# A two-batch macaron block (FFN, differential attention, FFN): one set of transposes for each layer norm, one pass of statistics, tile-wise load and store

### What is the reference?

```python
x = x + 0.5 * ffn(layernorm(x))     # router picks 4 of 16 heads, full attention of 64 wide heads, output 256 -> 1024
x = x + attn(layernorm(x))          # 8 pairs of 64 wide heads, causal, rotary, softmax1 - lam * softmax2
x = x + 0.5 * ffn(layernorm(x))
# ffn:  dist = softmax(mean over tokens of (x @ Wr + br)); the top 4 heads get gates;
#       q, k, v = gated projections; out = softmax(q k^T / 8) v; out @ Wo + bo
# attn: q, k = rotary(rmsnorm(x @ Wq.T)), rotary(rmsnorm(x @ Wk.T)); v = x @ Wv.T
#       out = (softmax(q1 k1^T / 8) - lam * softmax(q2 k2^T / 8)) v
#       out = layernorm(out) over the 128 features of a pair * (1 - lambda_init); out @ Wproj.T
```

### Which lines change?

Each of the four calls of `_ln_transposes` from a block that skips its norm is removed; the ones inside `_ln_finish` stay. The statistics after the loop over query blocks are removed; the ones inside the loop stay. Loading of x goes by tile, with the layer norm's sums of a tile behind its load; y is stored by tile in the output loop of the second FFN. The first FFN now goes through `emit_ffn`, which issues the loads of the query and key weights together, behind a wait for TensorE. The layer norm's stores rotate over four buffers instead of two. One wait in the attention core moves ahead of another.

```diff
+    def emit_load_ln(self, b, prev_stores=None):
+        P = self
+        xv = self.x_io.rearrange("(b t p) f -> b t p f", b=NB, p=128)
+        for tt in range(NT):
+            if prev_stores is not None and prev_stores.get(tt) is not None:
+                P.wait("sp", prev_stores[tt][0], prev_stores[tt][1])
+            ld = P.dma("sp", self.x_tile(tt), xv[b, tt])
+            P.wait("dve", ld[0], ld[1])
+            P.wait("act", ld[0], ld[1])
+            self._ln_tile(tt, with_router=True)
+        self._ln_finish(with_router=True)
...
@@ _ln_finish
-        st_ms = [None, None]
+        st_ms = [None, None, None, None]
+        slots4 = (self.qk_bf[:, 0:D], self.pt[:, 0:D], self.pt[:, 1024:2048],
+                  self.vprod[:, 0:D])
         for tt in range(NT):
             xt = self.x_tile(tt)
-            slot = (self.qk_bf if tt % 2 == 0 else self.pt)[:, 0:D]
-            if st_ms[tt % 2] is not None:
-                P.wait("dve", st_ms[tt % 2][0], st_ms[tt % 2][1])
+            slot = slots4[tt % 4]
+            if st_ms[tt % 4] is not None:
+                P.wait("dve", st_ms[tt % 4][0], st_ms[tt % 4][1])
...
@@ emit_ffn_out, in the loop over tiles
+            if fuse_store:
+                P.wait("sp", self.DVE, self.DVE.n)
+                yv = self.y_io.rearrange("(b t p) f -> b t p f", b=NB, p=128)
+                self.ystore_ms[tt] = P.dma("sp", yv[b, tt], self.x_tile(tt))
...
@@ emit_ffn
         if not skip_ln:
             self.barrier()
-        if skip_ln:
-            self._ln_transposes()
-        else:
             self.emit_ln(b, with_router=True, tag=f"ffn{ci}_{b}")
         if wq_prefetched:
+            P.wait("gps", self.PE, self.PE.n)
             P.dma("gps", self.big_b[:, 0:NC * D].rearrange("p (c f) -> p c f", f=D),
                   self.w["ffn_wkT"].rearrange("(c p) f -> p c f", p=128))
...
         else:
+            P.wait("gps", self.PE, self.PE.n)
             P.dma("gps", self.big_b[:, 0:NC * D].rearrange("p (c f) -> p c f", f=D),
                   self.w["ffn_wqT"].rearrange("(c p) f -> p c f", p=128))
...
@@ emit_attn_core, behind the loop over query blocks
-            st = self.stats
-            for qt in range(NT):
-                zraw = self.zstrip[:, 2048 + qt * 128: 2048 + (qt + 1) * 128]
-                P.dve(lambda e, zraw=zraw: e.bn_stats(st[:, 136:142], zraw))
-                P.dve(lambda e, qt=qt: e.bn_aggr(st[:, 192 + 2 * qt:194 + 2 * qt], st[:, 136:142]))
             dv = self.DVE.n
             P.wait("act", self.DVE, dv)
...
@@ emit_attn
-        if skip_ln:
-            self._ln_transposes()
-        else:
+        if not skip_ln:
             self.barrier()
             self.emit_ln(b, with_router=False, tag=f"attn_{b}")
...
@@ emit_all
+            for b in range(NB):
+                prev = dict(self.ystore_ms) if b > 0 else None
+                self.ystore_ms = {}
+                self.emit_load_ln(b, prev_stores=prev)
+                self._prefetch_attn_w = True
+                self.emit_ffn(b, 0, skip_ln=True, next_ln="plain")
+                self._prefetch_attn_w = False
+                self._prefetch_ffn_w = True
+                self.emit_attn(b, skip_ln=True, next_ln="router", w_prefetched=True)
+                self._prefetch_ffn_w = False
+                self.emit_ffn(b, 1, skip_ln=True, wq_prefetched=True, fuse_store=True)
+            self.barrier()
+            return
```

More of the change, by code:

```diff
@@ L360, in _ln_finish @@
             P.wait("act", self.DVE, self.DVE.n)
-            st_ms[tt % 2] = P.dma("act", self.lnx_d.rearrange("(t p) f -> t p f", p=128)[tt], slot)
+            st_ms[tt % 4] = P.dma("act", self.lnx_d.rearrange("(t p) f -> t p f", p=128)[tt], slot)
         self._ln_transposes()
@@ L645, in emit_ffn_attn, with emit_ffn_out @@
         self.tap(f"zffn_{b}_{ci}", self.zstrip[:, :])
-    def emit_ffn_out(self, b, ci, fuse_ln=None):
+    def emit_ffn_out(self, b, ci, fuse_ln=None, fuse_store=False):
         P = self
@@ L693, in emit_ffn_out, with emit_ffn @@
                 self._ln_tile(tt, with_router=(fuse_ln == "router"))
+            if fuse_store:
+                P.wait("sp", self.DVE, self.DVE.n)
+                yv = self.y_io.rearrange("(b t p) f -> b t p f", b=NB, p=128)
+                self.ystore_ms[tt] = P.dma("sp", yv[b, tt], self.x_tile(tt))
         if fuse_ln is not None:
             self._ln_finish(with_router=(fuse_ln == "router"))
-    def emit_ffn(self, b, ci, skip_ln=False, next_ln=None, wq_prefetched=False):
+    def emit_ffn(self, b, ci, skip_ln=False, next_ln=None, wq_prefetched=False,
+                 fuse_store=False):
         P = self
@@ L736, in emit_ffn @@
         P.wait("pe", self.DVE, self.DVE.n)
-        self.emit_ffn_out(b, ci, fuse_ln=next_ln)
+        self.emit_ffn_out(b, ci, fuse_ln=next_ln, fuse_store=fuse_store)
         self.barrier()
@@ L955, in emit_exp @@
                     P.wait("act", self.PE, av_ms.get(("pt", g % 4), 0))
-                    av = P.act(lambda e, pw=pw, g=g: e.activation(
+                    P.act(lambda e, pw=pw, g=g: e.activation(
                         out=self.big_b[:, (g % 4) * 1024:(g % 4) * 1024 + 1024],
@@ L959, in emit_exp @@
                     exp_ms[g % 2] = self.ACT.n
-                    return (av, av)
+                    return self.ACT.n
                 def emit_av(g, act_ms):
                     kts = (2 * g, 2 * g + 1)
+                    P.wait("pe", self.ACT, act_ms)
                     if oput[0] == 0:
@@ L966, in emit_av @@
                     for hi in range(2):
-                        P.wait("pe", self.ACT, act_ms[hi])
                         ob = obs[hi]
@@ L1108, in emit_all @@
         self.emit_setup()
+        self.ystore_ms = {}
+        if phases >= 99:
+            for b in range(NB):
+                prev = dict(self.ystore_ms) if b > 0 else None
+                self.ystore_ms = {}
+                self.emit_load_ln(b, prev_stores=prev)
[8 more added lines that the diff above has]
+            return
         for b in range(NB):
@@ L1140, in emit_all @@
                 self.barrier()
-                self._prefetch_attn_w = (phases >= 7)
-                self.emit_ffn_out(b, 0, fuse_ln=("plain" if phases >= 7 else None))
-                self._prefetch_attn_w = False
+                self.emit_ffn_out(b, 0)
                 self.barrier()
[L1145 to L1152, removed]
             self.emit_store_y(b)
-            if phases < 99:
-                break
+            break
         self.barrier()
```

### What does the profiler show before the change?

How to read it: one execution, slowest core, us unless ns; L and a number is a source line. 1 busy time by engine, 2 the same in 40 slices (tenths; PEclk the granted TensorE clock), 3 DMA queues, 4 the chain that set the end, 5 groups by cost and what they waited for, 6 DMA issues and landing times.

```text
span 4747.0 us, 58373 instructions; the slowest of 8 cores (4674.5 to 4747.0 us)
## 1 busy us (share of the span) xinstructions
PE 2595.9 (55%) x18326; PEld 1264.4 (27%) x18326; DVE 1569.7 (33%) x3885; ACT 1467.0 (31%) x1602; POOL 331.6 (7%) x258
## 2 busy tenths in 40 slices
PE   2367526366556447177623775363754655462775
PEld 0134102133333222044101341121332333211441
DVE  3121236523443434121231213365334344341212
ACT  1017313305445421017210173132153444310271
POOL 0000006600000000000000000065000000000000
PEclk9575558776667768575556755676776676685755
DMA  4310340040010130600243103401301001306002
GB/s 113 69 19 1 58 108 33 36 100 19 19 36 19 23 59 29 113 1 1 54 150 67 19 1 58 109 36 45 87 19 35 20 19 23 58 36 106 1 2 93
DMA packets 421275, 224.72 MB, mean 47 GB/s; under 512 B 358230, under 2 KB 366678, under 8 KB 420978
## 3 DMA queue, kind: packets, MB, share of 16 engines
q1 hardware_dynamic: 214610, 109.55, 8.7%
q10 hardware_dynamic: 180224, 67.13, 6.3%
q0 software_dynamic: 26144, 44.31, 5.9%
HBM read 114.20 MB, written 79.76 MB: 41 GB/s over the span
## 4 chain that ended last, share of the span: by engine, by line
PE 36%; DVE 20%; ACT 16%; DMA 10%; issue 9%; ACTq 6%; SPq 2%; DVEq 1%; POOL 0%; POOLq 0%
ACT big_b L956 8%; ACT big_b L594 6%; ACTq L202 5%; PE pw L977 5%; PE pw L936 4%; PE pw L614 3%; PE pw L676 3%; PE pw L525 3%; PE pw L792 2%; PE pw L1068 2%; PE pw L582 2%; PE pw L479 2%; PE pw L352 2%; PE pw L350 2%; DVE zstrip L1037 2%
## 5 line engine op out<-in xcount | busy, mean ns | idle before, releaser
L956 ACT ACTIVATE big_b<-pw,c 128x1024 bf16<-128x1024 f32 x576 | 641.2, 1113 | 684.0 <-PE pw L945 432.9
L977 PE MATMUL pw<-vstrips,big_b 128*128 128x129 bf16 x4352 | 448.5, 261 | 571.9 <-ACT big_b L956 458.3
L594 ACT ACTIVATE big_b<-pw 128x1024 bf16<-128x1024 f32 x512 | 523.8, 1023 | 728.9 <-PE pw L582 702.8
L977 PEld LDWEIGHTS pw<-vstrips,big_b 128*128 128x128 bf16 x4352 | 340.1, 117 | 708.7 <-issue 706.4
L769 PE MATMUL pw<-big_b,reg_a 128*128 128x512 bf16 x1024 | 281.9, 443 | 307.5 <-DMA reg_a<-lnx_d 166.8
L614 PE MATMUL pw<-vstrips,big_b 128*128 128x65 bf16 x4096 | 307.2, 240 | 156.6 <-ACT big_b L594 95.6
L936 PE MATMUL pw<-qk_strm 64*128 64x256 bf16 x2304 | 330.7, 339 | 33.4 <-DMA vstrips<-vhat_d 32.2
L614 PEld LDWEIGHTS pw<-vstrips,big_b 128*128 128x128 bf16 x4096 | 237.4, 125 | 359.8 <-issue 359.8
L582 PE MATMUL pw<-qk_strm 64*128 64x256 bf16 x2048 | 297.4, 403 | 6.7 <-issue 5.2
L317 ACT ACTIVATE scr<-x_res 128x1024 f32<-128x1024 f32 x96 | 101.5, 1057 | 482.1 <-DVE stats L315 377.2
L350 PE MATMUL pw<-scr,c 128*1 128x512 f32 x128 | 89.9, 792 | 280.8 <-DVE qk_bf L348 216.5
(11 more groups left out here) (174 smaller groups left out, 2879.7 us busy)
## 6 DMA issues: line engine op xcount, KB each, us to landing
x_res<-x SPq DMA_DIRECT2D x2, 8192.0 KB
y<-x_res SPq DMA_DIRECT2D x2, 8192.0 KB
lnx_d<-qk_bf ACTq DMA_DIRECT2D x48, 256.0 KB, 2.0
lnx_d<-pt ACTq DMA_DIRECT2D x48, 256.0 KB, 2.1
vstrips<-vhat_d SPq DMA_DIRECT2D x16, 516.0 KB
big_b<-ffn_wkT POOLq DMA_DIRECT2D x4, 2048.0 KB, 16.7
big_b<-ffn_wvT POOLq DMA_DIRECT2D x4, 2048.0 KB, 22.0
zhat_d<-zstrip SPq DMA_DIRECT2D x16, 512.0 KB
```

Of the source, the lines that this page charges most:

```text
L594: P.act(lambda e, pw=pw, g=g: e.activation(out=self.big_b[:, (g % 4) * 1024:(g % 4) * 1024 + 1024], in_=pw[:, 0:1024], func=AF.Exp, scale= ...
L956: av = P.act(lambda e, pw=pw, g=g: e.activation(out=self.big_b[:, (g % 4) * 1024:(g % 4) * 1024 + 1024], in_=pw[:, 0:1024], func=AF.Exp, s ...
L977: vst=vst, first=first, last=last: e.matmul(ob[:, qi * 129:(qi + 1) * 129], self.big_b[:, (g % 4) * 1024 + hi * 512 + ki * 256 + qi * 128: ...
```

### How long did it take before?

| what | before |
|---|---|
| time, median of 2 runs | 4775.86 us (4750.22 to 4801.49) |
| profiled execution, its own time | 4748.57 us |
| its span on the slowest core | 4747.0 us (cores 4674.5 to 4747.0) |
| mean granted TensorE clock, by core | 0.659 to 0.670 of full speed |
| TensorE busy | 2595.9 us (55%) |
| VectorE busy | 1569.7 us (33%) |
| ScalarE busy | 1467.0 us (31%) |
| chain that ended last | TensorE 36%, VectorE 20%, ScalarE 16%, DMA 10%, issue 9%, ScalarE's queue 6% |

### What was expected?

Serial tails, one engine or transfer working while TensorE stands still, were taken as the bound. Terms 175 + 47 + 70 + 48 + 48 + 18 + 10 = 416 us took 4748.6 to about 4333 us; with tails 4345 us, range 4270 to 4430.

### Faster or slower?

Change in run time: -9.5%.

The kernel takes 4295.1 us (median of 11 runs), the kernel before 4760.5 us (median of 10). The ratio is 0.9053, with a 95% interval of 0.9017 to 0.9089; the ratios, unlike the medians, leave out runs in which one die was held at a lower clock. The profiled execution took 4322.6 us, with a span of 4321.1 us on its slowest core, which had the lowest granted clock of the eight (0.659, against up to 0.684 on the others). The forecast was 4345 us, 4270 to 4430 us.

What follows compares the result with a forecast made beforehand.

Steps and rivals of the forecast that it cites:

- VectorE's second pass over the attention statistics: End of each of 16 head pairs: 177 us busy and idle, ahead of rescale and store; removal saves 175 us.
- The second sets of transposes: Sets removed after the first FFN and after attention, in both batches: saves 47 us and 70 us.
- The mis-sized term: Behind attention: two weight loads at 16.0 us each leave about 32 us of loading, with the router beside it.
- The load of x and the store of y: Start and end of each sequence: store saves 48 us; load beside statistics saves 40 us, setup some 8 us.
- The rest: Four buffers for the layer norm's stores save 18 us; earlier key weights in the first FFN save 10 us.
- the forecast collision of transposes and weight loads: First FFN: early key weights save 16 us but slow the transposes, leaving 5 us net, twice.
- The way to a slower kernel: Whole kernel: denser work holds TensorE's clock at 0.50, adding 547 us, to about 4890 us; chance of slower 0.01.
- A further 12 us added for tails: Whole kernel: a little added for tails, from about 4333 us to the predicted 4345 us.

### Why was the prediction right?

The mechanism was right: serial pieces of work, beside which TensorE stood still, went off the path, and the kernel lost nearly their whole length. The forecast was 4345 us; the kernel takes 4295 us against 4760 us, a ratio of 0.905. By the ratio the whole gain is 450 us (0.0947 of the 4747 us of the profiled execution before), and the pieces below are set against that.

**The main cause: VectorE's second pass over the attention statistics, at the end of each of 16 head pairs.** It was forecast at 175 us, from 177 us of busy time and gaps. With that pass put back alone the kernel was 193 us slower, 43% of the gain. The chain shows why: last statistics in the loop, then this pass, ScalarE's scale, the rescale, the store, and only after the store VectorE's first work on the next pair, each waiting for the one before; for 11 us of the pass TensorE executed nothing. That it is mainly the place that costs was shown by putting the same 512 instructions and 122 us of busy time inside the loop, where VectorE otherwise waits for TensorE: 47 us. In the kernels as they stand the distance from one pair's store to the next fell from 86.9 to 76.4 us, 169 us for 16 pairs, a little less than forecast. The put-back kernel shows more than that because its pairs take 88.3 us, longer than those of the kernel before with the same pass.

**The second sets of transposes** were forecast at 117 us: 47 us behind the first FFN and 70 us behind attention. Put back alone they cost 135 us. The traces say which half was too small. Behind the FFN the sets of 24.3 and 22.5 us went, as forecast. Behind attention the stretch from the first transpose to the first weight fold went from 93.5 to 51.4 us and from 92.7 to 52.1 us, 83 us in both sequences. The mis-sized term was the loading that remains: two weight loads were taken as twice 16 us, the time of one load alone, and put at 35 us with the router. Together they land in 23 us, as the first fold starts 24 us after the last transpose.

**The load of x and the store of y** were forecast at 96 us and cost 92 us when put back whole. The store's 25 us vanish but for a tail of 2.6 us, and the 22 us of statistics now run beside the load.

**The rest** was forecast at 28 us, 18 for four buffers and 10 for the first FFN. With the three large pieces put back together the kernel took 0.9953 of the time before, which leaves 22 us for the rest. The near hit is in part luck: in that kernel a pair of the attention core took 88.4 us against 86.9 us before, 24 us lost in 16 pairs that the forecast put at nothing, while the other stages gained some 45 us. Of these some 29 us lie in the loops that end in a layer norm, where VectorE's wait for its stores fell from 19.7 to 0.9 us, and some 15 us in the first FFN. There the forecast collision of transposes and weight loads is in the trace of the changed kernel: 47 us for a set that took 22 us before, gained back by the earlier key weights (from the first transpose to the projections 122.5 us before and 116.6 us after in the first sequence, 118.5 and 108.0 us in the second).

**The way to a slower kernel**, a clock held at 0.50 throughout by denser work, did not come: over seven pairs of the attention core TensorE had a granted clock of 0.69 before and 0.71 after, in the mean over both sequences and all eight cores. It gave nothing back either: TensorE took 330.8 us for that work before and 331.6 us after. Only with the pass put back into the changed kernel did the clock fall to 0.66, and TensorE took 341.8 us.

The total was 34 us short of the measured gain (416 against 450 us). Put back one by one, the statistics and the transposes were 18 us above their terms each, the load and store 4 us and the rest 6 us below, and 8 us come from adding differences that are known to about 20 us each. But the 18 us of the statistics are not seen between the two kernels as they stand, where that stage gained 169 us; they belong with the 24 us that the rest lost in the same stage. So the forecast was short in the transposes behind attention and in the smaller pieces, and not in its largest term. A further 12 us added for tails was not needed.

One thing stays open: what lengthens a pair by 1.4 us, some 23 us in all, when the pass stands in the tail of the changed kernel (88.3 us, and 88.4 us with all three pieces put back) and not in that of the kernel before (86.9 us). In this stage the code differs only in the two waits of TensorE ahead of the value matmuls, for ScalarE's exponentials and for VectorE's last use of the buffer: the change put the first ahead of the second, and has it once instead of twice. That makes the new order the likely cause, but no run shows it by itself. Without the pass the former order gave 75.7 us a pair against 76.0 to 76.4 us, and 0.903 against 0.905 in time, which the intervals do not tell apart.

### What carries over to other kernels?

An engine that is busy a third of the span can still hold the largest gain: ask which of its work stands between the last matmul of a stage and the first of the next, and read the price of that from the chain, gaps between instructions included. Work that must stay may be cheaper inside the loop, beside the engine that bounds it: here the same work cost 193 us behind the loop and 47 us in it. A transposing DMA and large loads issued together took about the sum of their times here (48 us, against 24 us for a set and 23 us for two loads), so that dropping a redundant set was worth more where it stood beside other loads (42 against 24 us), and it held ScalarE's queue, with the router's copies in it, for 30 us. When a piece is put back alone, compare its stage with the kernel before as well: the same pass cost 12.0 us a pair in the changed kernel, and the kernel before was only 10.6 us a pair slower.

### What was not expected of the hardware?

Two weight loads (4 MB read, 2 MB written each) in flight together landed in 23 us, where one alone took 16.0 us. Alone the load did not use all that the DMA engines could give: in the stretch of the single load the DMA share was 0.74 at 124 GB/s, in that of the two 0.99 at 182 GB/s. The stretch of the single load, before:

```profile
211.00:228.00 17.00, 0.22 (x3) 0.17 (x3) 0.16 (x1) 0.00 (x0) 0.87 (x1) 0.50 0.74 124
```

Who waits in a stretch that the DMA bounds can change while its length does not. Between the first FFN's attention and its output the store of the 1 MB result took 5.94 us before. After the change, with no barrier between the stages, it took 32.05 us. The chain of the kernel before, and then of the kernel after:

```profile
520.22 5.94 DMA zffn_d<-zstrip
526.62 16.13 SPq L202
542.87 19.16 DMA qk_strm<-zffn_d
```

```profile
483.68 32.05 DMA zffn_d<-zstrip
516.25 2.04 SPq L202
518.39 4.92 DMA qk_strm<-zffn_d
```

From the store's start to the end of the transposes it is 41.8 us before and 39.6 us after, with a DMA share of 1.02 and 0.97 in the windows around them: the DMA engines are full in both, with two weight loads for attention under way. Before, these were issued 1.9 and 2.8 us behind the store, which landed quickly, and the transposes waited; after, 0.5 us ahead of the store and 0.4 us behind it, and the wait moved to the store.
